# Two expert layers: where SyncE writes the zero rows of the second half, and after which stores GpSimd scatters

**Profiler page.** One profiled execution on the slowest core, in us unless ns is written; L12 is line 12 of the kernel. 1 busy time (PEld: TensorE's weight loads), 2 busy tenths in 40 slices (PEclk: granted clock), 3 DMA queues, 4 the chain that ended last, 5 costly groups with the idle time before them and its releaser, 6 DMA issues.

```text
span 1993.4 us, 55966 instructions
## 1 busy us (share of the span) xinstructions
PE 1632.2 (82%) x20443; PEld 1089.7 (55%) x20475; DVE 1338.7 (67%) x2809; ACT 969.2 (49%) x2251; POOL 774.9 (39%) x541
## 2 busy tenths in 40 slices
PE   4999997748878977887647889399999799997685
PEld 3777775513333432333246789267666566665675
DVE  5666666858999999999873444555555456667423
ACT  2555556647576666756324556144343233332443
POOL 0111114536676766676556635011111023232543
PEclk9999998979888988988958999699999899996798
DMA  5000030000000000000012222300001200000224
GB/s 138 18 13 16 16 103 1 1 0 0 0 1 1 0 0 0 0 0 0 0 46 71 73 59 56 98 16 15 13 16 42 68 2 0 0 0 18 69 60 115
DMA packets 91575, 57.17 MB, mean 29 GB/s; under 512 B 15880, under 2 KB 85379, under 8 KB 91456
## 3 DMA queue, kind: packets, MB, share of 16 engines
q1 hardware_dynamic: 80128, 40.87, 7.9%
q0 software_dynamic: 7168, 12.71, 2.0%
q10 hardware_dynamic: 4160, 2.10, 0.4%
HBM read 38.71 MB, written 19.01 MB: 29 GB/s over the span
## 4 chain that ended last, share of the span: by engine, by line
PE 60%; issue 11%; DVE 10%; POOL 5%; ACT 4%; DMA 3%; POOLq 3%; SPq 3%; DVEq 2%; ACTq 0%
PE PS L492 7%; PE PS L1208 6%; PE PS L529 4%; PE PS L1638 4%; PE PS L497 3%; PE PS L1627 3%; PE PS L536 3%; PE PS L519 3%; PE PS L1154 2%; DVE hs L1401 2%; PE PS L450 2%; POOL rows_by_expert L1898 2%; PE PS L546 2%; PE PS L393 2%; PE PS L470 2%
## 5 line engine op out<-in xcount | busy, mean ns | idle before, releaser
L841 POOL TENSOR_TENSOR qexp<-qT,mask 128x512 f32<-128x512 f32 (+1 forms) x96 | 127.3, 1326 | 718.6 <-DVE qT L638 458.4
L1460 POOL TENSOR_TENSOR hC<-hs,Cb 128x1024 f32<-128x1024 f32 x128 | 303.8, 2375 | 161.6 <-DVE hs L1401 116.0
L1401 DVE TENSOR_TENSOR_SCAN hs<-dA,PS 128x512 f32<-128x512 f32 x256 | 297.3, 1202 | 0.0
L1208 PE MATMUL PS<-hC,ident 128*128 128x512 f32 x512 | 270.5, 655 | 11.6 <-POOL hC L1460 9.0
L650 DVE TENSOR_REDUCE negm<-PS 128x8 bf16<-128x1024 f32 (+1 forms) x160 | 194.9, 1218 | 56.8 <-PE PS L450 53.2
L1303 ACT ACTIVATE dA<-delta,Aneg 128x504 f32<-128x504 f32 x256 | 167.9, 705 | 41.9 <-DVE delta L1359 41.4
L801 ACT ACTIVATE pT<-PS 128x512 f32<-128x512 f32 x192 | 107.5, 595 | 164.4 <-PE PS L497 103.0
L1394 DVE TENSOR_TENSOR PS<-u,PS 128x512 f32<-128x512 f32 x256 | 163.4, 683 | 16.5 <-PE PS L1220 13.7
L1208 PEld LDWEIGHTS PS<-hC,ident 128*128 128x128 f32 x512 | 104.0, 208 | 124.2 <-issue 100.5
L1638 PE MATMUL PS<-E_W,hT 128*128 x1024 | 142.3, 283 | 14.0 <-issue 11.3
L492 PE MATMUL PS<-qexp,kT 32*128 32x256 f32 x1024 | 145.0, 400 | 3.8 <-ACT pT L798 1.6
(11 more groups left out here) (281 smaller groups left out, 3389.9 us busy)
## 6 DMA issues: line engine op xcount, KB each, us to landing
xin<-rows_by_expert SPq DMA_DIRECT2D x128, 65.0 KB
ctxb<-in_ctx SPq DMA_DIRECT2D x64, 128.0 KB, 2.1
E_W<-in_ffn_W SPq DMA_DIRECT2D x32, 256.0 KB, 5.6
yb<-rows_by_token_U SPq DMA_DIRECT2D x16, 256.0 KB, 4.8
rows_by_expert<-zrows SPq DMA_DIRECT2D x32, 65.0 KB
X<-in_x ACTq DMA_DIRECT2D x4, 512.0 KB, 6.7
yb<-rows_by_token_V SPq DMA_DIRECT2D x8, 256.0 KB, 4.3
out<-X SPq DMA_DIRECT2D x8, 256.0 KB, 3.9
```

Of the source, the lines that this page charges most:

```text
L841: nc.gpsimd.tensor_tensor(qexp[:, p, 0:QN].rearrange("p (b h q) -> p b h q", b=BPT, h=HG), qT[:, p, :].rearrange("p (b q) -> p b q", b=BPT ...
L1208: last = nc.tensor.matmul(PS[:, B_Y[m], :], ident[:], hC[:, n % NX, m, :], start=n == 0, stop=n == DSTATE - 1)
L1401: nc.vector.tensor_tensor_scan(hs[:, n % NH, m, :], dA[:, n % NA, m, :, :].rearrange("p b q -> p (b q)"), PS[:, B_X + m, :], 0.0, ALU.mult ...
L1460: nc.gpsimd.tensor_tensor(hC[:, n % NX, :, :], hs[:, n % NH, :, :], Cb[:, n % 2, :].unsqueeze(1).to_broadcast([P, HALVES, CHUNK]), ALU.mul ...
```

**Starting point.**

| what | value |
|---|---|
| measured, median of 3 | 1999.67 us |
| profiled execution: its own time | 1995.71 us |
| profiled execution: span | 1993.4 us |
| PE busy | 1632.2 us (82%) |
| DVE busy | 1338.7 us (67%) |
| ACT busy | 969.2 us (49%) |
| POOL busy | 774.9 us (39%) |
| L1898 scatters, x96 | 93.4 us busy, mean 972 ns |
| tile loop of U, first to last store | 1067.71 to 1246.13 us |
| tile loop of V, first to last store | 1868.22 to 1973.15 us |

**Task.**

```python
# U: the two best experts of each token, ReLU
weights, sel = jax.lax.top_k(xs @ Wg, 2)
weights = softmax(weights)
h = relu(einsum('td,edf->etf', xs, W1) + b1[:, None, :])      # 128 -> 512
out_e = einsum('etf,efd->etd', h, W2) + b2[:, None, :]        # 512 -> 128
out = einsum('tk,tkd->td', weights, out_e[sel, tok[:, None]])

# V: the best expert of each token, exact GELU
top1 = argmax(x @ gate_W + gate_b)
out += (gelu(flat_x * mask @ W1[e] + b1[e]) @ W2[e] + b2[e]) * mask   # mask: top1 == e, for e in 0..7
```

**Change tried.** SyncE writes the eight zero blocks of the second half one by one, each after a load of the first half, beginning at its middle (load 20 in U, load 12 in V), instead of all after its last load. GpSimd issues its remaining scatters after three of every four stores, instead of after every store: in U after stores 0 to 30, not 0 to 23, in V after stores 0 to 14, not 0 to 11. Their number is unchanged, and so is all else.

```diff
+                def zero_rows(b, e):
+
+                    if e == 0:
+                        sp.wait_ge(Z["tab_ready"], base["tab_ready"] + b + 1)
+                    end = sp.value_load(ends_i[0:1, b, e:e + 1], min_val=0, max_val=BATCHES * EXPERTS * REGION - P)
+                    sp.dma_start(xs[bass.ds(end, P), :], zrows[:]).then_inc(Z["zeros_in"], 16)
+
                 def rows_there(b):
 
-                    sp.wait_ge(Z["tab_ready"], base["tab_ready"] + b + 1)
-                    for e in range(EXPERTS):
-                        end = sp.value_load(ends_i[0:1, b, e:e + 1], min_val=0,
-                                            max_val=BATCHES * EXPERTS * REGION - P)
-                        sp.dma_start(xs[bass.ds(end, P), :], zrows[:]).then_inc(Z["zeros_in"], 16)
                     sp.wait_ge(Z["zeros_in"], base["zeros_in"] + 16 * EXPERTS * (b + 1))
                     for p in range(2):
                         sp.wait_ge(Z[f"scat{p}"], base[f"scat{p}"] + 16 * K * TB // 2 * (b + 1))
 
+                for e in range(EXPERTS):
+                    zero_rows(0, e)
                 rows_there(0)
                 for j in range(NIN):
                     load(j, j)
                 for j in range(NIN, NTB):
                     load(j, j % NIN)
+                    if NTB // 2 <= j < NTB // 2 + EXPERTS:
+                        zero_rows(1, j - NTB // 2)
                 rows_there(1)
                 for j in range(NTB, NT):
                     load(j, j % NIN)
...
+                left = iter(turns[first:])
                 for j in range(NT):
                     store(j, j % NIN)
-                    for g, k, c in turns[first + j:first + j + 1]:
-                        scatter(g, k, c)
+                    if j % 4 < 3:
+                        for g, k, c in islice(left, 1):
+                            scatter(g, k, c)
```

More of the change, by code:

```diff
@@ L1 @@
 from contextlib import ExitStack
+from itertools import islice
 import concourse.bass as bass
```

**Effect.** The changed kernel takes 1973.55 us (median of 4 runs, 1972.66 to 1974.38) where the kernel before takes 1999.41 us (4 runs, 1996.06 to 2000.34).

The account below looks back on a forecast made before the run. GpSimd was taken to set the pace while scatters are mixed in (2.57 us a tile), TensorE without them (1.95), and zero writes the stop between halves. Savings of 9.1 + 6.2 + 5.1 = 20.4 us gave 1979.3 us, range 1973 to 1988.

Parts of the forecast that it names:

- the stop between the halves goes: Between the halves of both tile loops: zero writes among earlier loads remove the stop, saving 9.1 us in U, 6.2 in V.
- spreading the scatters saves 5.1 us in U: First 32 stores of U: scatters after three of four stores use GpSimd's idle time, 72.1 us against 77.2.
- The last scatter, behind store 30, held up no load: End of U's first half: the last scatter goes out before store 32 allows load 40, so it delays nothing.
- zero writes among the loads cost nothing: SyncE's queue: a zero write and a load take about 1 us each, less together than 2.25 us a tile.
- V's stop is worth 6.2 us: Between V's halves: the store after the stop waits 7.16 us instead of about 0.97, so 6.2 us are saved.
- the scatters add nothing there: V's first half: the backlog of stores already filled GpSimd's time, so spreading its 12 scatters was counted as nothing.

**Why the prediction was right, and what it mis-sized.**

**The main cause.** The eight zero writes of the second half stood in one piece on SyncE between the last load of the first half and the first load of the second: 8.0 us to issue, 2.0 to 2.2 until the last had landed and the next load went out, 1.9 to 2.1 until that load's tile was turned, 11.9 to 12.2 us in each loop (two traces of the kernel before). TensorE's tiles already loaded covered a part of it. With the zero writes moved alone, the two tile loops fell from 283.4 and 284.0 us (two traces of the kernel before) to 265.5 and 264.9: 18.5 us of the 25.5 that both edits bring by the same reckoning (258.2). The other 7.0 come from spreading the scatters, all in U. The whole kernel measured 1975.9 and 1983.4 us in two sessions, against 2001.7 and 2003.3 of before.

**That the stop between the halves goes: right.** In U stores 32 to 37 were forecast to give back 9.1 us; they gave 9.25 (18.89 to 9.64). A further 1.1 us came in the rest of U's loop (82.30 to 81.20), which the sum left out. It isn't shown to be the change's: that stretch took 84.38 us in the second trace of the kernel before and 81.71 with the scatters spread and the stop left standing.

**That spreading the scatters saves 5.1 us in U: right.** GpSimd needs 1.30 us a store and 1.27 a scatter; while both follow each other it sets the pace of 2.57 us a tile, and TensorE's 1.9 to 1.95 leaves it idle once the scatters have ended. Spread over 31 stores, the 24 scatters use that idle: stores 0 to 32 took 72.32 us, forecast 72.1. Alone, the spreading took 5.0 us off U. Where the zero writes had already been moved it took 7.4 off (170.5, the mean of two traces, to 163.2), 6.0 of them in stores 0 to 32. The last scatter, behind store 30, held up no load: the first load of the second half went out 2.4 us after store 32 had started, and none of U's loads followed its store sooner than 2.28 us.

**That zero writes among the loads cost nothing: right.** With each written twice, 16 writes more in the two loops, U took the same 163.2 us. V took 0.9 us more, all of it at the store between the halves: the last of the doubled writes went out behind the last load of the first half, and the next load waited 2.3 us, until it had landed.

**That V's stop is worth 6.2 us: too small.** This is the term that failed. It was taken from the idle time at one store (7.16 less 0.97), and V's loop gained 9.9 us (104.93 to 95.03), of which 6.25 at that store and 3.9 over the four stores ahead of it, less 0.9 over the first 16 (the spreading's: 37.5 us with the scatters spread alone, 36.7 before), plus 0.7 behind. In the trace of before TensorE had waited 1.51 us for a tile 14 us ahead of the end of the stop and run its next matmuls at the lower clock: the first eight W1 matmuls behind the wait took 1.92 us, against 1.06 for the eight after. The kernel before, in V (L1619 turns a tile, L1627 is W1, L1548 the zero writes, L1540 the loads):

```profile
1905.82 0.33 PE L1619 MATMUL PS<-ident,xin 128*128 128x128 f32 x1 [1.51 <-DMA xin<-rows_by_expert]
...
1907.76 1.92 PE L1627 MATMUL PS<-exT,wcur 128*128 128x128 f32 x8
...
1908.33 7.99 SPq L1548 DMA_DIRECT2D rows_by_expert<-zrows  x8
...
1911.19 1.06 PE L1627 MATMUL PS<-exT,wcur 128*128 128x128 f32 x8
...
1918.32 5.11 SPq L1540 DMA_DIRECT2D xin<-rows_by_expert  x5
...
1920.36 0.33 PE L1619 MATMUL PS<-ident,xin 128*128 128x128 f32 x1 [4.32 <-DMA xin<-rows_by_expert]
```

The prediction counted nothing for that delay, as if it were a loss beside the stop. But when the next half can start is fixed by SyncE, so the delay only hid a part of the stop. SyncE comes to the zero writes after the last load of the first half, and that load waits for the store eight tiles before it, store 15 in V: the first zero write went out 40.1 and 39.7 us after store 0 in two traces of the kernel before, and 39.8 with the scatters spread alone. (In U it is store 31, which came sooner with the scatters spread, and the first zero write with it: 75.1 us after store 0, not 79.5 or 78.4. So there the spreading paid even with the stop in place.) Two runs show it in the times. With the scatters spread and the zero writes left behind the last load, the delay was missing, the stores ahead took 6.34 us and not 11.47, and store 21 came 12.02 us after store 20 and not 8.14: V's loop gained 0.8 us in all. A second trace of the kernel before had a shorter wait, 0.69 us; the idle at the stop was 8.87 us, not 7.16, and V's loop the same to 0.1 us. With the zero writes moved alone V's loop took 94.7 us, twice, and with both edits 95.0. V's whole gain comes from moving the zero writes; the scatters add nothing there, as was forecast.

**The clock.** Around each stop TensorE's granted clock was low (0.80 to 0.85 over the stretches there, 1.00 in the same stretches after), and behind the stop its matmuls ran at the 1.2 GHz level for the first tile. After a wait of 7.67 us in U eight W2 matmuls (L1638) took 2.07 us, where they take 1.06 at 2.4 GHz:

```profile
1160.18 2.07 PE L1638 MATMUL PS<-E_W,hT 128*128 x8 [0.38 <-issue]
...
1163.71 1.06 PE L1638 MATMUL PS<-E_W,hT 128*128 x8
```

Over V's stores 16 to 20, ahead of the stop, the granted clock was 0.85 where TensorE had waited 1.51 us; in the second trace, where it had waited 0.69, it was 1.00 and eight W1 matmuls took 1.06 us.

**The landings.** The chain has two landings in it, during which SyncE or TensorE only waits: 2.0 us from the end of V's last zero write to the next load, and 2.04 us from the issue of that load to the turning of its tile (1918.32 to 1920.36). The Trainium skill, page DMA: Bandwidth & Descriptors, section Anatomy of one DMA — SWDGE (gpsimd) path, puts the fixed part of a transfer at about 2.0 us, for transfers that GpSimd issues. SyncE's 65 KB loads come close to it: the first load behind the stop took 1.9 to 2.1 us to the turning of its tile in the four loops traced of the kernel before. The same section says that DMA engines don't wait on semaphores, since any such wait happens on the issuing sequencer. The traces agree: nothing was issued by SyncE between the eighth zero write, over at 1916.32, and 1918.32, though a buffer was free: the store that the next load needed had started at 1904.88.

**The size of the whole.** Forecast 1979.3 with 1973 to 1988, measured 1973.55, 0.55 us inside the edge; as the part of the program that the change doesn't touch varied by 11 us between traces, that it fell inside is in part luck. The two loops gained 25.2 us against 20.4 forecast; 3.7 of the 4.8 missed are V's stop, and 1.1 lie in U's stores behind its stop.

**What stays open.** Why TensorE waits for a tile just after the last scatter when scatters follow every store (0.69 to 1.52 us in five of eight loops traced), and hardly when they follow three of four (once in eight loops, 0.87 us). The load of a tile waits for the store eight tiles before, and landing times of load and store vary; no run changed the number of load buffers. Nor was it tried what the gain would be with scatters spread still further.

**What to carry to other kernels.**

When a queue's engine issues a block of transfers in one piece at a seam of the loop, count the whole chain from its first issue to the first tile behind it, and compare the loop's length between fixed points (first store, last store); the idle time at one instruction shows only what other delays didn't cover. Transfers whose data are ready early belong between the loads, where the engine waits anyway, and the last of them some loads ahead of the seam, so that it has landed. An engine that sets the pace in one part of a loop and idles in the next gains from spreading its work, as far as the last piece still comes before what depends on it, and where no other engine's chain fixes when the next part starts.

**What the runs showed of the hardware.**

The unchanged rest of the program varied by 11 us between traces (1705.5 to 1716.7 us), on different chips and builds, while the loops repeated to 0.7 us (before: 283.4 and 284.0) and 0.6 us (zero rows alone: 265.5 and 264.9). One and the same edit measured 1975.9 and 1983.4 us. For a change of under 1%, the stretch it acts on told more than the median.
